# Stores of the sorted blocks' results issued by the ACT engine instead of the sync engine

## What was changed

The store of a pair's result is issued by ScalarE, directly behind the copy that fills the buffer. ScalarE first waits for its own copy's completion. SyncE's loop issues the loads alone. The waits of loads, copies and gathers are as before.

```diff
@@ -995,17 +995,8 @@
                 sp.dma_start(moved[x % LOADS][:], d["rows"][c][2 * P * j:2 * P * (j + 1)].rearrange("(b p) n -> p b n", p=P))\
                     .then_inc(loaded[x % LOADS], 16)
 
-            def store(x):
-                _, c, j = plan.order[plan.of_move[x]]
-                sp.wait_ge(y_out, x + 1)
-                sp.dma_start(d["results"][c][2 * P * j:2 * P * (j + 1)].rearrange("(b p) n -> p b n", p=P), y[x % STORES][:])\
-                    .then_inc(y_stored[x % STORES], 16)
-
-            for x in range(-LOADS, len(plan.of_move) + 3):
-                if 0 <= x + LOADS < len(plan.of_move):
-                    load(x + LOADS)
-                if 0 <= x - 3 < len(plan.of_move):
-                    store(x - 3)
+            for x in range(len(plan.of_move)):
+                load(x)
             if out is not None:
                 for g, (_, first) in enumerate(groups):
                     sp.wait_ge(combined, g + 1)
@@ -1094,6 +1085,10 @@
                 if x >= STORES:
                     act.wait_ge(y_stored[x % STORES], 16 * (x // STORES))
                 act.copy(y[x % STORES][:].rearrange("p b n -> p (b n)"), p_y[h % 2][:]).then_inc(y_out, 1)
+                _, c, j = plan.order[i]
+                act.wait_ge(y_out, x + 1)
+                act.dma_start(d["results"][c][2 * P * j:2 * P * (j + 1)].rearrange("(b p) n -> p b n", p=P), y[x % STORES][:])\
+                   .then_inc(y_stored[x % STORES], 16)
 
             for s in range(total):
                 for i in plan.steps(0, s):
```

## The program it belongs to

```python
    def _L1_ffn_ref(x, router_weight, router_bias, w_gate, w_up, w_down):
        ...
        B, S, H = x.shape
        E = w_gate.shape[0]
        xf = x.reshape(-1, H)
        combine = _route(xf, router_weight, router_bias)      # 4 of 16 experts a token
        out = jnp.zeros_like(xf)
        for e in range(E):
            g = xf @ w_gate[e].T
            u = xf @ w_up[e].T
            y_e = jax.nn.silu(g) * u @ w_down[e].T
            out = out + combine[:, e:e + 1] * y_e
        return out.reshape(B, S, H)
    ...
    h = h + _L1_ffn_ref(_layernorm(h, axis=-1), ...)
```

## The kernel as it stood

| what | value |
|---|---|
| time, median of 3 runs | 2028.76 us (2026.44 to 2032.96) |
| the profiled execution | 2024.74 us, span 2022.8 us |
| busy share PE, DVE, ACT, POOL | 78%, 55%, 37%, 25% |
| PE busy, 1560 to 1600 us (steady pairs) | 37.16 of 40 us, granted clock 1.00 |
| PE busy, 1700 to 1900 us | 146.90 of 200 us, granted clock 0.88 and 0.86 |
| chain that ended last: another core or an unknown queue | 9% |
| stores of `y` | 96, of 256 KB each |

### Its profile

How to read it: one execution, slowest core, us unless ns; L and a number is a source line. 1 busy time by engine, 2 the same in 40 slices (tenths; PEclk the granted TensorE clock), 3 DMA queues, 4 the chain that set the end, 5 groups by cost and what they waited for, 6 DMA issues and landing times. The chain is left out here.

```text
span 2022.8 us, 38453 instructions
## 1 busy us (share of the span) xinstructions
PE 1577.0 (78%) x14168; PEld 1343.0 (66%) x14168; DVE 1111.1 (55%) x2162; ACT 747.5 (37%) x1207; POOL 514.8 (25%) x442
## 2 busy tenths in 40 slices
PE   7979999999997699999688898734164865837663
PEld 6868878887886488888566766624154754837552
DVE  5635654465446877777667777645042443424433
ACT  5334434443343322222376667301032422413321
POOL 3052011100100401011233333153623233063233
PEclk9999999999999899999898999655586877959876
DMA  6235133113300200000000000352233443535444
GB/s 243 76 119 196 65 110 111 54 58 110 102 2 5 70 8 12 11 0 0 4 1 2 2 0 1 130 195 79 101 112 122 148 131 126 151 119 162 139 127 162
DMA packets 113735, 170.37 MB, mean 84 GB/s; under 512 B 11584, under 2 KB 90816, under 8 KB 112704
## 3 DMA queue, kind: packets, MB, share of 16 engines
q1 hardware_dynamic: 96704, 127.95, 19.3%
q0 software_dynamic: 14016, 39.86, 6.2%
q10 hardware_dynamic: 2880, 0.63, 0.2%
HBM read 84.52 MB, written 83.89 MB: 83 GB/s over the span
## 5 line engine op out<-in xcount | busy, mean ns | idle before, releaser
L1055 POOL DMA_INDIRECT e_xn<-results,e_row_of x128 | 129.1, 1009 | 324.6 <-DMA results<-e_y 240.3
L114 PE MATMUL e_p_gu<-e_w_hi,e_xt_hi 128*128 x384 | 127.5, 332 | 98.5 <-DVE e_xt_lo L1137 79.2
L1137 DVE TENSOR_TENSOR e_xt_lo<-e_p_xt,e_xt_hi 128x512 fp32r<-128x512 f32 x112 | 77.1, 689 | 180.3 <-ACT e_xt_hi L1074 110.0
L114 PEld LDWEIGHTS e_p_gu<-e_w_hi,e_xt_hi 128*128 128x128 f32 x384 | 82.7, 215 | 104.5 <-issue 104.4
L1037 POOL DMA_INDIRECT rows<-e_xn,e_row_of x112 | 111.3, 994 | 102.7 <-DVE e_row_of L1249 69.2
L1074 ACT CAST e_xt_hi<-e_p_xt 128x512 fp32r<-128x512 f32 x112 | 66.4, 592 | 144.0 <-remote 66.9
L114 PE MATMUL e_p_gu<-e_w_hi,e_xt_lo 128*128 x384 | 117.8, 307 | 2.0 <-issue 2.0
L114 PE MATMUL e_p_gu<-e_w_lo,e_xt_hi 128*128 x384 | 117.8, 307 | 1.8 <-issue 1.8
L114 PE MATMUL e_p_y<-e_w_hi,e_hid_hi 128*128 x192 | 75.0, 391 | 55.9 <-issue 34.8
L114 PE MATMUL a_J<-a_xt_hi,w_qk_hi 128*128 128x512 f32 x256 | 107.3, 419 | 7.6 <-DVE a_xt_lo L1729 5.6
L1081 ACT ACTIVATE e_gated<-e_p_gu 128x256 f32<-128x256 f32 x96 | 37.1, 386 | 196.3 <-PE e_p_gu L114 124.8
(11 more groups left out here) (321 smaller groups left out, 4915.9 us busy)
## 6 DMA issues: line engine op xcount, KB each, us to landing
rows<-a_zero SPq DMA_DIRECT2D x24, 1024.0 KB, 6.3
e_moved<-rows SPq DMA_DIRECT2D x96, 256.0 KB
results<-e_y SPq DMA_DIRECT2D x96, 256.0 KB
pa_x<-in_x SPq DMA_DIRECT2D x7, 1536.0 KB, 6.8
w_qk_in<-in_we SPq DMA_DIRECT2D x16, 384.0 KB, 7.7
we_parts<-w_qk_in SPq DMA_DIRECT2D x16, 384.0 KB, 2.3
we_parts<-a_e_lo SPq DMA_DIRECT2D x16, 384.0 KB, 2.4
e_w_hi<-we_parts SPq DMA_DIRECT2D x4, 1536.0 KB
```

The lines of the kernel that those rows point to most:

```text
L114: mm = eng.matmul(out, lhs[a], rhs[b], start=start and n == 0, stop=stop and n == len(terms) - 1)
L1055: pool.indirect_dma_start(out=yg[g % RING][:, n * top_k + k, :], out_offset=None, in_=d["results"][c][0:rooms[c] * P], in_offset=bass.Indi ...
L1137: dve.tensor_tensor(xt[1][i % 2][:], p_xt[i % 2][:], xt[0][i % 2][:].bitcast(F32), ALU.subtract).then_inc(xt_lo, 1)
```

## Forecast, written ahead of the run

The prediction took TensorE to bound the second routed layer's pipeline; 3 us of costs less 0.6 us gave about +2 us on 2028.76, so 2031 us, range 2018 to 2043.

## Timing with the edit

Slower: a run takes 0.68% more time than it did.

The changed kernel takes 2044.24 us (median of 11 runs, 2036.42 to 2051.80), the kernel before 2030.95 us in the runs beside it (11 runs, 2023.39 to 2037.36). The ratio is 1.0068, with a 95% interval of 1.0048 to 1.0088. The profiled execution took 2044.52 us, span 2042.7 us; that of before 2024.74 us, span 2022.8 us. All the loss lies in the last layer: TensorE's busy time and everything up to 1400 us are alike in both traces, and from the first copy of `y` to the last there are 577.0 us before and 596.1 us after, 19.1 of the 19.9 us by which the two profiled executions differ. The medians lie 13.3 us apart, so this pair of traces shows somewhat more than the usual loss.

A forecast was written before the change was run, and what follows sets the result against it.

The forecast's parts named there:

- stretches without a named waiter: Second routed layer: stretches of 10 to 20 us in which all engines wait for something the trace doesn't name; not a store.
- nothing is gained in the steady step: Steady step: SyncE already issued the store 0.03 us after the copy, so moving it to ScalarE gains nothing there.
- ScalarE's 0.5 to 0.6 us are absorbed: Steady step: ScalarE's wait and issue delay its cast, which still ends at 1572.9, before the next activation at 1573.12 us.
- the account of what moves: Whole pipeline: 96 store issues move from SyncE to ScalarE, each costing ScalarE perhaps 0.36 to 0.47 us.
- the first store's delay: Start of the pipeline: loads held the first store, whose copy ended by 1414.1, until its issue at 1463.1 us.
- The sum of about +2 us: Whole kernel: 3 us of costs less 0.6 us given back, about +2 us on 2028.76.
- the strongest way to the other side: Some of ScalarE's five unnamed waits before the copy, 38.6 us, are stores behind loads; a third gives 2016 us; faster 0.23.
- the drain and some ten restarts: End of the pipeline and restarts behind VectorE's bursts: each pays 0.2 to 0.5 us, together some 3 us.
- a freed copy: Among all 96 copies only one waited for a store; freeing the stores gives back about 0.6 us.

## Review

### Why the prediction was wrong

**The outcome and its cause.** The change made the kernel 0.68% slower (0.48 to 0.88%), 2044.24 us against 2030.95. The main cause is not the work that ScalarE took over, but what SyncE did with its freedom: it issued each load of sorted rows 0.49 us after the start of the copy of `y` instead of 1.09 us, no longer behind the store. The first packets of that load then fell on TensorE's sequencer while it read the second block's expert index from SBUF, and that read went from 407 to 796 ns on the mean of the regular steps. It stands in the middle of the down product, where only three queued matmuls cover its beginning, so the interval from one pair to the next grew from 3.40 to 3.80 us. Three measurements carry this. In the kernel before, with nothing changed but the load issued ahead of the store by the same engine, a loss of the same size appeared: 1.0078 (1.0047 to 1.0109), with the read at 620 ns and the interval at 3.72 us. With the reads and the instructions behind them left out of both kernels, 2.3 us of the 13.3 us remained, and the interval was 2.81 us in both. And in the changed kernel, with the loads held until ScalarE's cast, the read was back at 416 ns and the interval at 3.42 us. The time came back only half way, to a ratio of 1.0036 (1.0014 to 1.0058). The early load is not alone in slowing the read: without ScalarE's store it added 9.3 us to the 96 second reads, with that store close behind it 22.0 us.

**That TensorE bounds the layer, and that stretches without a named waiter interrupt it: right, but taken too loosely.** TensorE was 37.16 of 40 us busy, and the rest of each step was read as nothing. It was a hole of 0.26 to 0.36 us in each step, marked "issue", in the middle of one product. It is the most exposed wait of the steady step, 79 times and 36.2 us in all before the change and 89 times and 86.6 us after it (28.8 us of these in one hole of another kind), and the prediction did not ask what it was.

**That nothing is gained in the steady step because SyncE issued the store 0.03 us after the copy: right.** ScalarE issues it 0.02 us after.

**That ScalarE's 0.5 to 0.6 us are absorbed: right for ScalarE.** The cast started at 1573.89 us, 1.09 us after the copy's start instead of 0.49, and ended 0.19 us before the activation began, which still followed TensorE. ScalarE's wait alone, put into the kernel before, gave 0.9993 (0.9972 to 1.0015).

**The step that failed: the account of what moves.** The prediction counted 96 issues that move from one engine to another and asked whether the receiving engine had room. It did not ask what the engine that is relieved does sooner. The loads were taken as unchanged, with only the first store's delay noted, and the term "loads 0.6 us earlier in each step" is missing from the sum. At 0.40 us for each regular interval it is worth more than all others: the 77 intervals under 5 us of the changed kernel take 287.6 us, 3.73 on the mean, against 260.3 us for 76 before, 3.43 on the mean. That is 27.3 us more, one interval more among them, while the 18 longer ones take 8.1 us less than the 19 before; together the 19.1 us between the profiled executions in this stretch.

**The sum of about +2 us, and the strongest way to the other side.** The sum, 3 us for the drain and some ten restarts less 0.6 us for a freed copy, had the right sign and a sixth of the size. The sign is luck, for what made the loss is not in it. The 0.6 us did vanish: no copy waits for a store in the trace of the changed kernel. The 3 us were never measured by themselves; ScalarE's wait alone costs 0.15% at most, which is 3 us. The gain from stores stuck behind loads did not come: the first store was issued at 1414.7 us instead of 1463.1, and ScalarE's unnamed waits before the copy were 50.5 us instead of 38.6, not fewer. The rival, that some of these waits were stores stuck behind loads and that the kernel would gain, fell with it. The range of 2018 to 2043 us missed by 1.2 us.

**What stays open.** With the loads behind the cast 0.36% were left over the kernel before. ScalarE's wait can be 0.15% of it at most. The issue itself, the later place of the loads, or a different fall of the long stalls could be; in that run's trace the 73 intervals under 5 us had a mean of 3.41 us, no more than before, and 22 of 5 us and over added up to 342.5 us instead of 316.7 for 19. With the load issued first on SyncE alone, the trace likewise shows more in long intervals than in regular ones, so the reads explain that loss only in part. Moving the reads ahead of the transposes of the hidden values, with all else as in the changed kernel, did not win anything back either (1.0089, 1.0055 to 1.0124): the hole went with them. Why the start of a load slows a read from SBUF, in which part of the path they meet, no run here shows.

**Two queues, one set of engines.** The Trainium skill, "DMA: Bandwidth & Descriptors", section "Issuing engines are not separate DMA queues", says that transfers started by different engines run on the same 16 DMA engines and interleave, and that more issuing engines save only issue time. The trace agrees that a queue of its own did not make the store independent of the load: ScalarE's stores, issued 0.6 us after the start of the copy, moved most of their data only from 2.8 us on, behind the load's; with the loads late their data began at 1.4 to 1.5 us. An even interleaving it does not show: between 1.4 and 2.6 us only some 20 of a store's 256 packets ran.

### What to carry to other kernels

When an issue is moved off an in-order queue, list what stood behind it and work out where those transfers will now fall, not only whether the new engine has room. Look in the chain for short holes marked "issue" in the middle of a product: a register read there is a serial latency that here the start of a load lengthened, and 0.4 us in each of some 50 regular steps outweighs a delay that slack absorbs. An edit meant to restore an old timing should be checked against the trace first: one wait put back moved the load by 0.12 us only, and the kernel lost 1.68%.

### What the runs showed of the hardware

- A read of one word from SBUF by TensorE's sequencer took 0.31 us at the median in a quiet time (the shortest about 0.29, but for a few records of a few ns that are not explained), and 0.62 to 0.95 us on the mean, up to 1.04 us in 1566 to 1590 us, when it fell on the first packets of a load into SBUF. The Trainium skill, "DMA: Bandwidth & Descriptors", section "Latency and other measured facts", gives about 600 ns as the floor of a `tensor_load`; here 0.31 us is measured, and it decides.
- The first packets of a load of 256 KB took 91 to 172 ns on the mean, those 1 us later and those of a store 40 to 65 ns. With a store's packets beside it the read took 407 and 416 ns on the mean, 0.1 us more than in a quiet time.
- Without the reads the kernel before took 0.9805 of its time (0.9771 to 0.9839): 192 reads of an index, with the register and check instructions behind them, cost some 40 us. Of each two only the one inside the product shows in the chain, where the break costs nearly 0.6 us: the product takes 0.71 us in one piece, and 0.35, a hole of 0.31 to 0.36 and 0.62 us with the read in it.
- In every trace of the study 18 to 25 intervals of 5 us and over between pairs add up to 308 to 360 us; some of 5.0 to 5.1 us are regular steps that VectorE's additions hold up. In a long one, in the kernel before, the last matmul of a projection is on record as ended at 1509.8 us, the activation on ScalarE that waits for it starts at 1517.97 us, marked "remote", and TensorE's next instruction at 1522.4 us, while GpSimd's indirect transfers run. What delays them was not tried.
